# Macaron block (routed FFN, linear attention, routed FFN): K features with tokens on the partitions, R in float16 parts, the next tokens' transposes moved

**Trace summary.** One profiled execution on the slowest core, in us unless ns is written; L12 is line 12 of the kernel. 1 busy time (PEld: TensorE's weight loads), 2 busy tenths in 40 slices (PEclk: granted clock), 3 DMA queues, 4 the chain that ended last, 5 costly groups with the idle time before them and its releaser, 6 DMA issues.

```text
span 818.0 us, 15457 instructions
## 1 busy us (share of the span) xinstructions
PE 727.4 (89%) x5695; PEld 544.5 (67%) x5695; DVE 514.0 (63%) x1174; ACT 368.7 (45%) x591; POOL 272.9 (33%) x245
## 2 busy tenths in 40 slices
PE   2457799999999999999999999987999999999993
PEld 2443588787777876466767676763687787777873
DVE  4890467767766763556668666743667767766751
ACT  3740446634743650433543354332545733744550
POOL 3377223451353343001232123224142352343232
PEclk9558799999999999999999999998999999999997
DMA  9972994342432003601220110101332331433000
GB/s 307 334 256 102 312 342 161 103 158 73 142 108 91 31 14 101 209 1 59 72 79 15 52 51 32 43 24 42 115 114 89 127 131 51 142 109 116 8 1 0
DMA packets 63657, 88.21 MB, mean 108 GB/s; under 512 B 5485, under 2 KB 56049, under 8 KB 63416
## 3 DMA queue, kind: packets, MB, share of 16 engines
q1 hardware_dynamic: 56696, 74.05, 27.6%
q0 software_dynamic: 6912, 13.51, 4.8%
HBM read 59.20 MB, written 38.04 MB: 119 GB/s over the span
## 4 chain that ended last, share of the span: by engine, by line
PE 57%; DVE 18%; issue 9%; POOL 7%; ACT 5%; DMA 3%; SPq 0%; POOLq 0%; DVEq 0%; ACTq 0%
PE ps L851 18%; PE ps L865 17%; PE ps L870 9%; PE ps L759 6%; POOL routed L526 4%; DVE w_lo L1164 3%; DVE xs L1149 2%; DVE r_st L1013 2%; DVE arena L1178 1%; PE ps L970 1%; PE ps L968 1%; ACT rows_first L731 1%; DVE arena L1276 1%; ACT r_xn_both L608 1%; ACT r_xn_both L664 1%
## 5 line engine op out<-in xcount | busy, mean ns | idle before, releaser
L664 ACT ACTIVATE arena<-ps,b_cols 128x640 f16<-128x640 f32 x128 | 101.8, 796 | 198.2 <-PE ps L851 114.9
L1178 DVE TENSOR_TENSOR arena<-r_xn_both,arena 128x640 f16<-128x640 f32 x128 | 123.4, 978 | 68.3 <-ACT r_xn_both L664 68.3
L851 PE MATMUL ps<-xT_hi,w_hi 128*128 128x320 f16 x512 | 111.3, 299 | 0.3 <-DVE xT_lo L1172 0.3
L851 PE MATMUL ps<-xT_hi,w_lo 128*128 128x320 f16 x512 | 111.3, 299 | 0.0
L851 PE MATMUL ps<-xT_lo,w_hi 128*128 128x320 f16 x512 | 111.3, 299 | 0.0
L664 ACT ACTIVATE r_xn_both<-ps,b_cols 128x640 f32<-128x640 f32 x128 | 101.2, 791 | 0.0
L865 PE MATMUL ps<-w_hi,arena 128*128 128x256 f16 x640 | 83.0, 273 | 15.6 <-DVE w_lo L1164 12.9
L551 POOL DMA_INDIRECT out_dram<-y_rows,y_idx x40 | 41.3, 1032 | 152.6 <-DVE y_rows L1193 129.5
L551 POOL DMA_INDIRECT x_rows<-y_rows,y_idx x40 | 41.1, 1028 | 153.1 <-DVE y_rows L1193 130.3
L541 POOL TENSOR_SCALAR w_hi<-w_sb 128x1024 f16<-128x1024 f32 x32 | 88.7, 2800 | 0.3
L1187 DVE SCALAR_TENSOR_TENSOR y_b<-ps,b_sb 128x256 f32<-128x256 f32 x80 | 33.9, 424 | 78.7 <-PE ps L870 78.7
(11 more groups left out here) (157 smaller groups left out, 1253.9 us busy)
## 6 DMA issues: line engine op xcount, KB each, us to landing
w_sb<-in_L_ffn_w_dram SPq DMA_DIRECT2D x32, 1024.0 KB, 6.1
routed<-filler SPq DMA_DIRECT2D x2, 5200.0 KB, 28.9
xe<-routed SPq DMA_DIRECT2D x14, 650.0 KB, 4.2
rows_first<-in_L_attn_x_dram SPq DMA_DIRECT2D x8, 512.0 KB, 8.0
out_dram<-rows SPq DMA_DIRECT2D x8, 512.0 KB, 3.1
x<-x_rows SPq DMA_DIRECT2D x7, 512.0 KB, 4.5
b_sb<-in_L_ffn_b_dram SPq DMA_DIRECT2D x1, 1024.0 KB, 14.1
xe<-routed SPq DMA_DIRECT2D x2, 390.0 KB, 3.6
```

What stands on the lines that cost most here:

```text
L664: nc.scalar.activation(dst.rearrange("p (a t) -> p a t", a=2), ps[:, b:b + 2, 0:HALF], ACT.Relu, scale=H_SCALE / W_SCALE, bias=b1_cols[:, ...
L851: mm = nc.tensor.matmul(ps[:, b + a, 0:HALF], w_part[:, k, m * P:(m + 1) * P], x_part[:, k, a * HALF:(a + 1) * HALF], start=(k == 0 and i ...
L1178: nc.vector.tensor_tensor(hT_lo[:, m, :], h_full[:, m % 2, :], hT_hi[:, m, :], ALU.subtract).then_inc(s_hlo, 1)
```

**Timings so far.**

| | before |
|---|---|
| median of 3 runs | 817.54 us (816.84 to 819.61) |
| profiled execution, its own time | 819.71 us |
| its span | 818.0 us |
| mean granted TensorE clock | 0.954 |
| TensorE matmul busy | 727.4 us (89%) |
| VectorE busy | 514.0 us (63%) |
| ScalarE busy | 368.7 us (45%) |
| GpSimd busy | 272.9 us (33%) |

**Computes.**

```python
def _feature_map(x, R):
    x = x / math.sqrt(HEAD_DIM)
    proj = jnp.einsum('bhnd,dm->bhnm', x, R)
    sq_norm = jnp.sum(x * x, axis=-1, keepdims=True)
    return jnp.exp(proj - 0.5 * sq_norm)
...
q = split_heads(x @ Wq.T + bq)          # 16 heads of 16
k = split_heads(x @ Wk.T + bk)
v = split_heads(x @ Wv.T + bv)
q_prime = _feature_map(q, R)
k_prime = _feature_map(k, R)
kv = jnp.einsum('bhnd,bhne->bhde', k_prime, v)
z = 1.0 / (jnp.sum(q_prime, axis=-1) + 1e-08)
out = jnp.einsum('bhnd,bhde,bhn->bhne', q_prime, kv, z)
...
return out @ Wo.T + bo
```

**Change tried.**

- The projections Q and K stay scaled by W_SCALE x QSCALE in PSUM. ScalarE reads each twice: once to write the float16 part qk_hi with the bias added, once to write its square qk2 in f32. VectorE then writes the rest, qk_lo, in float16. Before, VectorE wrote qk in f32 and ScalarE squared it.
- Three of ScalarE's four head blocks come ahead of its copies of the output's transpose, the fourth behind them.
- R is split into r_hi and r_lo (float16, scaled by 16). The projection part of a feature is three float16 products; the square part is still an f32 product, with minus_half_head scaled to match.
- Q features have channels on the partitions as before. K features are computed in tokens x channels, with qk_hi, qk_lo and qk2 as the stationary operands, 128 columns at a time, and ScalarE's exponential writes kt. The array kf, its transposes and the copy to kt are gone.
- The transposes of the next batch's tokens (tokens_T) come at the end of the step before, ahead of the transposes of the routed rows (rows_T), where they were at the start of their step.
- On ScalarE the exponentials that write kt stand where those of kf stood: behind route_norm and ahead of route_evacuate; the copy that stood behind route_evacuate is gone.

```diff
@@ -23,6 +23,7 @@
 
 
 W_SCALE, H_SCALE = 64.0, 8.0
+R_SCALE = 16.0
 
 
 def macaron_kernel(nc, x, Wq, bq, Wk, bk, Wv, bv, Wo, bo, R, wg, w1, b1, w2, b2, out):
...
@@ -150,9 +154,9 @@
         def in_arena(block, n):
             return arena[:, block * SEQ:(block + n) * SEQ].rearrange("p (k t) -> p k t", k=n)
 
-        qk = w_raw[:, :, :, :].rearrange("p w m d -> p (w m d)").rearrange("p (k t) -> p k t", k=2 * KD)
+        qk_hi, qk_lo = [v.rearrange("p (k t) -> p k t", k=2 * KD)
+                        for v in half_precision(w_raw[:, :, :, :].rearrange("p w m d -> p (w m d)"))]
         qk2 = in_arena(0, 2 * KD)
-        kf = in_arena(2 * KD, KD)
         o_tok = in_arena(3 * KD, KD).rearrange("p k t -> p (k t)")
 
 
...
@@ -344,6 +350,9 @@
             return idx_first[:, r, :] if r < NBAT else r_idx[r % 2]
 
         QK_ORDER = [1, 2, 0, 3]
+
+        def w_scale(i):
+            return W_SCALE * QSCALE if i < 2 else W_SCALE
 
         block = ctx.enter_context(nc.Block())
 
@@ -500,7 +509,7 @@
             pool.tensor_copy(kv[:, :, P:P + NH],
                              same_head[:, :].rearrange("p (a h d) -> p a h d", a=1, d=HEAD_DIM)[:, :, :, 0]
                              .to_broadcast([P, KD, NH])).then_inc(s_const, 1)
-            pool.tensor_scalar(minus_half_head[:, :], same_head[:, :], -0.5, None, ALU.mult).then_inc(s_const, 1)
+            pool.tensor_scalar(minus_half_head[:, :], same_head[:, :], -0.5 * W_SCALE * R_SCALE, None, ALU.mult).then_inc(s_const, 1)
 
             def route_rstd(n, h, r):
                 at = route_mv(r)[:, :, 1:2]
@@ -592,10 +601,11 @@
             for i in range(4):
                 act.wait_ge(s_wT_pe, i + 1)
                 nc.scalar.activation(wT_hi[:, i, :, :].rearrange("p k d -> p (k d)"), ps[:, i, :], ACT.Copy,
-                                     scale=W_SCALE).then_inc(s_wT, 1)
+                                     scale=w_scale(i)).then_inc(s_wT, 1)
             act.wait_ge(s_wT_pe, 5)
             nc.scalar.mul(b1_cols[:, :], ps[:, 4, 0:E * FM], H_SCALE).then_inc(s_wT, 1)
             nc.scalar.mul(qk_bias[:, :], ps[:, 4, E * FM:E * FM + 2 * KD], QSCALE).then_inc(s_wT, 1)
+            nc.scalar.mul(qk_bias_up[:, :], ps[:, 4, E * FM:E * FM + 2 * KD], w_scale(0)).then_inc(s_wT, 1)
 
             def route_norm(n, h, r):
                 at = route_rows(r)
@@ -684,6 +694,16 @@
                     nc.scalar.activation(a_xn[:, j, :], x1[r % 2][:, j, :], ACT.Identity,
                                          scale=a_rs[:, j, 1:2], bias=a_rs[:, j, 0:1]).then_inc(s_axn, 1)
 
+            def heads_in(n, r, i):
+                c = QK_ORDER[i]
+                act.wait_ge(s_qkps, 2 * KD * n + i + 1)
+                if i == 0 and r >= 1:
+                    act.wait_ge(s_fps, 2 * KD * n)
+                nc.scalar.activation(qk_hi[:, c, :], ps[:, 4 + c, :], ACT.Identity,
+                                     bias=qk_bias_up[:, c:c + 1]).then_inc(s_qkhi, 1)
+                nc.scalar.activation(qk2[:, c, :], ps[:, 4 + c, :], ACT.Square, scale=1.0 / W_SCALE,
+                                     bias=qk_bias[:, c:c + 1]).then_inc(s_qk2, 1)
+
             def attend(n, h, r):
                 early, late, placed = r < NBAT, 1 <= r <= NBAT, r >= 2
                 if early:
@@ -694,6 +714,9 @@
                         nc.scalar.copy(a_xT_hi[:, k, :], ps[:, k, :]).then_inc(s_axhi, 1)
                 if placed:
                     route_exp(NBAT + n - 2, h, NBAT + r - 2)
+                if early:
+                    for i in range(3):
+                        heads_in(n, r, i)
                 if late:
                     act.wait_ge(s_otp, n)
                     if r >= 2:
@@ -701,11 +724,7 @@
                     for k in range(KD):
                         nc.scalar.copy(oT_hi[:, k, :], ps[:, k, :]).then_inc(s_ohi, 1)
                 if early:
-                    for i, c in enumerate(QK_ORDER):
-                        act.wait_ge(s_qk, 2 * KD * n + i + 1)
-                        if i == 0 and r >= 1:
-                            act.wait_ge(s_fps, 2 * KD * n)
-                        nc.scalar.activation(qk2[:, c, :], qk[:, c, :], ACT.Square).then_inc(s_qk2, 1)
+                    heads_in(n, r, 3)
                 if r < NBAT - 1:
                     norm(n + 1, h, r + 1)
                 if early:
@@ -713,22 +732,19 @@
                         act.wait_ge(s_fps, 2 * KD * n + c + 1)
                         if c == 0 and r >= 2:
                             act.wait_ge(s_ops, n - 1)
-                        nc.scalar.activation(qf[r % 2][:, c, :], ps[:, 4 + c, :], ACT.Exp).then_inc(s_f, 1)
+                        nc.scalar.activation(qf[r % 2][:, c, :], ps[:, 4 + c, :], ACT.Exp,
+                                             scale=1.0 / (W_SCALE * R_SCALE)).then_inc(s_f, 1)
                 if late:
                     route_norm(NBAT + n - 1, h, NBAT + r - 1)
                 if early:
-                    for c in range(KD):
-                        act.wait_ge(s_fps, 2 * KD * n + KD + c + 1)
-                        if c == 0 and r >= 1:
-                            act.wait_ge(s_ktps, n)
-                        nc.scalar.activation(kf[:, c, :], ps[:, 4 + KD + c, :], ACT.Exp).then_inc(s_f, 1)
+                    for i in range(2):
+                        act.wait_ge(s_fps, 2 * KD * n + KD + i + 1)
+                        if i == 0 and r >= 2:
+                            act.wait_ge(s_kvps, n - 1)
+                        nc.scalar.activation(kt[r % 2][:, 2 * i:2 * i + 2, :], tok_banks(6)[:, 2 * i:2 * i + 2, :],
+                                             ACT.Exp, scale=1.0 / (W_SCALE * R_SCALE)).then_inc(s_kt, 1)
                 if late:
                     route_evacuate(NBAT + n - 1, h, NBAT + r - 1)
-                if early:
-                    act.wait_ge(s_ktps, n + 1)
-                    if r >= 2:
-                        act.wait_ge(s_kvps, n - 1)
-                    nc.scalar.copy(kt[r % 2][:, :, :], tok_banks(6)).then_inc(s_kt, 1)
 
             norm(0, 0, 0)
             steps(act, 0, 3, NBAT - 1, NBAT + 2, attend)
...
@@ -883,22 +899,25 @@
             keep_warm(5, WARM_SLOTS)
             steps(pe, 0, 2, E - 2, E, expert)
 
+            def tokens_T(n, h, r):
+                if r >= 2:
+                    pe.wait_ge(s_x2, 2 * (n - 1))
+                for j in range(NJ):
+                    pe.wait_ge(s_axn, NJ * n + j + 1)
+                    for k in range(KD):
+                        mm = nc.tensor.transpose(ps[:, k, j * P:(j + 1) * P],
+                                                 a_xn[:, j, k * P:(k + 1) * P], ident[:, :])
+                mm.then_inc(s_atp, 1)
+
             def attend(n, h, r):
                 early, late, placed = r < NBAT, 1 <= r <= NBAT, r >= 2
                 b, rb = n - 1, r - 1
-                if early:
-                    if r >= 2:
-                        pe.wait_ge(s_x2, 2 * (n - 1))
-                    for j in range(NJ):
-                        pe.wait_ge(s_axn, NJ * n + j + 1)
-                        for k in range(KD):
-                            mm = nc.tensor.transpose(ps[:, k, j * P:(j + 1) * P],
-                                                     a_xn[:, j, k * P:(k + 1) * P], ident[:, :])
-                    mm.then_inc(s_atp, 1)
+                if r == 0:
+                    tokens_T(0, 0, 0)
                 if r == 0:
                     keep_warm(7, WARM_X1[1])
                 if late:
-                    pe.wait_ge(s_kt, b + 1)
+                    pe.wait_ge(s_kt, 2 * (b + 1))
                     pe.wait_ge(s_v, b + 1)
                     for m in range(KD):
                         mm = product(ps[:, 2, m * P:(m + 1) * P],
@@ -909,6 +928,7 @@
                     logits(NBAT + n - 2, h, NBAT + r - 2)
                 if late:
                     pe.wait_ge(s_kv, b + 1)
+                    pe.wait_ge(s_f, KD * (b + 1))
                     for bank, first, blocks in OUT_BANKS:
                         for g in range(first, first + blocks):
                             j, m = g // KD, g % KD
@@ -922,7 +942,7 @@
                 if early:
                     pe.wait_ge(s_axlo, KD * (n + 1))
                     if r >= 1:
-                        pe.wait_ge(s_kt, n)
+                        pe.wait_ge(s_kt, 2 * n)
                     for i, c in enumerate(QK_ORDER):
                         w, m = c // KD, c % KD
                         if c == 0 and late:
@@ -962,29 +982,32 @@
                         if j % 2 == 1:
                             mm.then_inc(s_yps, 1)
                 if early:
-                    for c in range(2 * KD):
+                    for c in range(KD):
                         if c == 0:
                             pe.wait_ge(s_qk, 2 * KD * (n + 1))
-                        nc.tensor.matmul(ps[:, 4 + c, :], r_heads[:, :], qk[:, c, :], start=True, stop=False)
```

(66 more changed lines are left out.)

**Forecast.** A loop through the other engines, with TensorE nearly full, was taken to bound the steady batch. First batch -2.7 us, five middle batches +1, last two about -1.0 and -1.5: sum -4.2, giving 813.3 us, range 809.0 to 817.5.

**After the run.** Faster: a run takes 1.0% less time than it did.

The changed kernel takes 810.12 us (median, 809.23 to 810.26) against 818.12 us before (816.84 to 819.61): a ratio of 0.9899, 95% interval 0.9880 to 0.9919, 8.0 us or 1.0% faster. The forecast was 813.3 us with 809.0 to 817.5: the time lies inside, near its lower end, and the gain is nearly twice the 4.2 us forecast.

The account below looks back on a forecast made before the run.

Parts of the forecast that it names:

- this loop: Attention steady batch: r_idx, scatters, next batch's rstd, residual rows, normalisation, K features and KV bound the period, with TensorE nearly full.
- The first batch: Start of attention: features end 0.5 us earlier and one exponential follows before the KV product, -2.7 us.
- the width of the K exponentials: Middle steps, ScalarE: two 1024-wide exponentials of about 1.0 us each, so r_xT_lo starts about 457.4 instead of 456.47.
- The five middle steps: Middle batches of attention: steady period grows by 0.1 to 0.25 us, together +1 us.
- The last two steps: Last two attention batches: no token statistics ahead of the mask, so the shorter K path counts, about -1.0 and -1.5 us.
- the mask behind r_xT_lo and the next token statistics: Middle steps, VectorE: 3.1 us of work ahead of the mask, which comes at 460.55.
- The slower one: Five middle loops: late r_xT_lo, ScalarE's second PSUM pass and later V copy add 1.5 us each; about 820 us; slower 0.09.
- The faster one: Every batch: if the loop has slack, TensorE's 1.5 us and the waits come back; 806 us; no separate chance given.

**Why the prediction was right about the direction and short by half.**

**The main cause, and that it was seen.** Computing K's features with tokens on the partitions is the gain: with that part alone, R in f32 and nothing else moved, the kernel takes 806.65 us, 10.7 us less than before. In the attention stage (from VectorE's first a_rs, the scales and shifts of the first batch's tokens, to its last r_idx, the row indices for the scatters) it takes 9.5 us off 236.9. It pays because the K features are a link of a loop through all engines: residual rows, row statistics, row normalisation, K features, K'V (the product of the K features and V), the mask that VectorE lays on it (kv), output, slots, scatters. Eight transposes (1.09 us), the copy of 1.01 us behind them and the waits between engines leave it. The prediction named this loop and said that TensorE's own time does not set the period; both held. The float16 parts alone save 0.8 us of feature time per batch (6.0 us against 6.87), and the kernel took 817.24 us against 817.39. In the five middle steps the mask of the kernel before had waited only 0.4 to 0.8 us for K'V, and 0.7 us a step came back; in the last two, with no token statistics ahead of it, it had waited 2.5 and 2.2 us, and 2.1 came back in each.

**The first batch.** The features were to end 0.5 us earlier and one exponential to follow instead of transposes and a copy: -2.7 us. K'V starts 7.44 us behind the first feature product, 9.91 before: -2.5, of which 0.3 are the features. This step held.

**The step that failed: the width of the K exponentials.** For the middle steps the prediction took the exponentials that write kt (the K features with tokens on the partitions) as two of 1024 columns at about 1.0 us each. That is the time of the old copy of kt, one instruction over all 1024 (1.01 us). The change splits the same 1024 columns into two exponentials of 512; both together lasted 1.05 us, and those of kf (the old layout) had lasted 1.06. So the parts r_xT_hi and r_xT_lo of the routed rows, which ScalarE and VectorE write next, come hardly later, where 0.9 us was forecast: from the start of the K exponentials to the mask it was 4.85 us, where the prediction had 5.64 and the kernel before 5.48. The five middle steps were to lose 1 us together; with the K part alone they gained 3.6, 0.7 a step. The last two steps were to gain 2.5 us and gained 4.2. The diff shows the width: its slices 2 * i:2 * i + 2 take two rows of 256.

**What the mask waits for.** The prediction had the mask behind r_xT_lo and the next token statistics, and that is measured: VectorE had no idle time ahead of the mask, and with the statistics moved behind the slots the kernel took 800.18 us instead of 810.12. TensorE then had no wait there and was busy for 49.54 of 50 us. What the prediction did not follow up is the other side of this order: TensorE, now done with K'V early, stands still for 1.0 to 1.2 us in each middle step.

**What was missed: the moved token transposes, which took 3.5 us back, 2.6 of it through the clock.** The prediction has no term for the move. In two of the steps in the changed kernel's trace the granted clock fell to 0.50 behind that wait, and the output product took 3.79 and 3.73 us instead of 2.12. The moved transposes bring this about. They fill no wait: TensorE waits for the normalised rows there in any case. They let it reach the idle stretch 0.2 us sooner, and the idle stretches add up to 6.2 us instead of 5.2. With the transposes back at their old place the kernel took 806.75 us, with no slow output product in its trace. With the move kept and four filler products in the idle stretch it took 807.24, also with none; step by step only the two slow ones became shorter, by 1.3 us each. So 2.6 of the 3.5 us that the move costs in the attention stage are the clock. The other 0.9 us are order: the transposes of the routed rows come behind those of the tokens, r_xT_hi starts 1.18 instead of 0.95 us behind the first K exponential, and the mask comes later with it. The Trainium skill, "TensorE: Matmul & The Clock Gate", section "What's actually happening", says that the throttled state is the default and that activity releases it; the trace agrees on the two levels, 0.50 and 1.00 (1.2 and 2.4 GHz). It shows no sharp bound: a wait of 1.19 us had a slow product behind it in one step and none in another, and in one further kernel 0.99 us had one where 1.20 had none.

**A gain at the entry that the change may not own.** The first features start 12.6 us behind the first a_rs instead of 14.0, as nine filler products (they compute nothing that is used and keep TensorE busy) took 2.11 us at full clock instead of 3.79 at half. With TensorE's wait for the float16 part r_lo of R moved behind the forty fillers that come earlier they still did, so this 1.5 us is not put down to the change. Two of eight traces show the low clock at this place, those of the kernel before and of the K part alone; all six with the float16 parts do not. Whether these parts bring the full clock about, and by which step, stays open.

**The sum.** In the attention stage: K part -9.5 us, entry clock -1.5, moved transposes +3.5 (225.8 to 229.3; clock 2.6, order 0.9), float16 parts nothing that shows (with the K part, 225.8 against 227.4 less the 1.5 of the entry): -7.5, and 7.6 was measured. The forecast had 4.2 where the K part alone brought 9.5. Most of that error was hidden by the 3.5 us of the move, which it did not have either. That the time fell inside the range is in part luck: with the transposes not moved the kernel takes 806.75 us, below the range's 809.0.

**The prediction's two rivals.** The slower one, 1.5 us more for each middle loop through ScalarE's second read of the head blocks and a late r_xT_lo, did not come: adding the float16 parts to the K part leaves the stage at 225.8 us against 225.9 (227.4 less the 1.5 of the entry), though ScalarE is busy for 383.2 instead of 360.8 us. The faster one, 806 us, has nearly the time of the K part alone by another way: it had TensorE's saved time come back in every batch, and with the K part alone the features take longer, 7.00 us against 6.87. What came back was the mask's wait for K'V.

**Why the float16 parts give nothing.** In K's new layout each block costs 0.45 us either way. The f32 product of R is only 0.22 us at 128 columns; three float16 products take 0.17, and the f32 product of the squares behind them advances by 0.28 instead of 0.22. For Q they save 0.43 us a batch, where TensorE has time to spare. The Trainium skill, "FP8 and Floating Point Precision", section "TensorE Precision Notes", counts four passes for a true f32 product. The trace agrees for 512 columns: 0.86 us against 0.216 for a float16 one.

**What to carry to other kernels.**

Where an engine is nearly full and yet a loop through the others sets the period, price a change by the link that it takes out of the loop, not by the engine's time that it saves. Read the width of an instruction from its slices in the diff before taking its duration from a row of another width. When one engine gets ahead of the loop, look at where its new idle time will lie: ahead of dense TensorE work it can cost the clock, and it shows which instruction of another engine should go first. Here the mask ahead of the statistics was worth more (9.9 us, 2.6 of them the clock's) than the whole change.

**What the runs showed of the hardware.**

- Idle stretches of TensorE of about 1 us, between dense stretches, were at times enough for the granted clock to fall to 0.50 for some 3.4 us: twice in the changed kernel, once in the variant with the later wait at the entry, and never where fillers had cut the stretch to 0.16 to 0.32 us. The length of the wait alone does not tell which.
- Four products of 512 columns a step that do no work, in the idle stretch ahead of the output product, made the kernel 2.9 us faster. One fall of the clock in a running step cost 1.3 us, against the same step with the fillers.
- An f32 product of 128 columns advances by 0.22 us (0.28 behind float16 ones), three float16 ones by 0.17: splitting an operand into float16 parts pays at 512 columns (0.65 against 0.86 us) and hardly at 128.
